# Interleaving input statistics with the prefix-sum loop, and four staging buffers for the slot weights

### Which function is being tuned?

```python
# per batch element, x is [4096, 1024]
x = x + layernorm(cummean(layernorm(x)))          # softmax of a causal mask of zeros = running mean
h = gelu(concat[layernorm(x), slot_mean] @ w1 + b1)
logits = (h @ w2 + b2) / (abs(tau) + 0.1)         # 64 slots
alpha = softmax over the top 8 logits, scattered to 64 slots
si = (alpha.T @ layernorm(x)) / alpha.sum(0)      # 64 x 1024
r, z, n = GRU gates from si @ Wih.T and S @ Whh.T
S_new = (1 - z) * n + z * S
q, k, v = S_new @ wq, S_new @ wk, S_new @ wv      # wq, wk: 1024 x 256; wv: 1024 x 1024
y = layernorm(S_new + softmax(q k.T / 16) v)
slot_values = y @ wvp
x = x + layernorm(alpha @ slot_values @ wo)       # computed as alpha @ (slot_values @ wo)
```

### Which lines change?

In the prefix-sum stage the statistics of group g come right ahead of pairs 2g and 2g + 1 in VectorE's order, instead of all ahead of pair 0. ScalarE takes the square root of group g at tile 4g of its loop, after the square root of the pair and the carry of that step. In the slot stage wst has four quarters, and a chunk is loaded when TensorE has finished with the chunk four before it.

```diff
-            for pr in range(NPAIR):
-                if pr >= 1:
...
+                for pr in (2 * g, 2 * g + 1):
+                    if pr >= 1:
+                        v.wait_ge(sSSG, V(("sq2", pr - 1), 0))
+                        val["pC", pr - 1] = post(SM_S2, SM_B2, SM_G2, SM_MC, 2 * (pr - 1), 2, sco=44)
+                    v.wait_ge(sCS, 2 * pr + 2)
+                    for j in (2 * pr, 2 * pr + 1):
+                        VBN(bn6c[:, j * 12:j * 12 + 6], pcs[j % 3][:, 0:DH])
+                        val["bn6c", pr] = VBN(bn6c[:, j * 12 + 6:j * 12 + 12], pcs[j % 3][:, DH:D])
+                    val["cC", pr] = combine(SM_MC, SM_VC, bn6c, 2 * pr, 2, c_e2[:, 2 * pr:2 * pr + 2])
...
-            for g in range(NG):
-                sc.wait_ge(sSVG, V(("cA", g), 0))
-                val["sq1", g] = SACT(SC(SM_G1, 4 * g, 4), SC(SM_VX, 4 * g, 4), AF.Sqrt)
+            pass
             for j in range(NT + 3):
...
                     val["cv", sb_i] = SACT(carry[:], ptot[0:1, :], AF.Identity)
+                if j % 4 == 0 and j < NT:
+                    g = j // 4
+                    sc.wait_ge(sSVG, V(("cA", g), 0))
+                    val["sq1", g] = SACT(SC(SM_G1, 4 * g, 4), SC(SM_VX, 4 * g, 4), AF.Sqrt)
                 if j < NT:
                     sc.wait_ge(sSVG, V(("pA", j // 4), 0))
...
-            wst = sb4("wst", [P, 2 * D], BF16)
+            wst = sb4("wst", [P, 4 * D], BF16)
...
-                        if k >= 2:
-                            s.wait_ge(sWSc, k - 1)
-                        s.dma_start(out=wst[:, (dc % 2) * D:(dc % 2) * D + wdt],
+                        if k >= 4:
+                            s.wait_ge(sWSc, k - 3)
+                        s.dma_start(out=wst[:, (dc % 4) * D:(dc % 4) * D + wdt],
                                     in_=w_hbm.rearrange("(c p) q -> p c q", p=P)[:, dc, :]).then_inc(sems[dc], 16)
```

More of the change, by code:

```diff
@@ L839, in _ @@
                         t.wait_ge(sems[dc], 16)
-                        wc = wst[:, (dc % 2) * D:(dc % 2) * D + DQ]
+                        wc = wst[:, (dc % 4) * D:(dc % 4) * D + DQ]
                         for qc in range(2):
@@ L906, in _ @@
                     t.wait_ge(semWS[dc], 16)
-                    wc = wst[:, (dc % 2) * D:(dc % 2 + 1) * D]
+                    wc = wst[:, (dc % 4) * D:(dc % 4 + 1) * D]
                     for h in range(2):
```

### Where does the old version spend its time?

One profiled execution on the slowest core, in us unless ns is written; L12 is line 12 of the kernel. 1 busy time (PEld: TensorE's weight loads), 2 busy tenths in 40 slices (PEclk: granted clock), 3 DMA queues, 4 the chain that ended last, 5 costly groups with the idle time before them and its releaser, 6 DMA issues.

```text
span 878.7 us, 7011 instructions; the slowest of 8 cores (868.1 to 878.7 us)
## 1 busy us (share of the span) xinstructions
PE 358.2 (41%) x1737; PEld 129.4 (15%) x1737; DVE 343.3 (39%) x1049; ACT 274.9 (31%) x344; POOL 163.2 (19%) x91
## 2 busy tenths in 40 slices
PE   0000015565556635788683146641123474222220
PEld 0000000000000002434342132221111111000000
DVE  0007873332333256564511005560020201888883
ACT  0000015345543444665833017730001100333332
POOL 2001002344324440000000010000000000655564
PEclk9999999997555555978985555555555575555555
DMA  7996998999970002000003530025523132224324
GB/s 195 253 275 176 118 120 95 120 115 100 120 96 0 0 1 37 1 1 1 1 1 72 108 73 1 1 36 111 109 56 96 49 96 72 97 96 164 123 96 191
DMA packets 69287, 76.29 MB, mean 87 GB/s; under 512 B 53216, under 2 KB 57312, under 8 KB 68640
## 3 DMA queue, kind: packets, MB, share of 16 engines
q0 software_dynamic: 4800, 22.25, 22.4%
q1 hardware_dynamic: 64448, 53.60, 21.2%
HBM read 68.72 MB, written 36.70 MB: 120 GB/s over the span
## 4 chain that ended last, share of the span: by engine, by line
PE 30%; DVE 30%; DMA 13%; issue 9%; ACT 8%; another core or an unknown queue 8%; DVEq 1%; POOLq 0%; ACTq 0%; POOL 0%; SPq 0%
DVE bn6x L192 11%; PE p_h L562 8%; DVE tmp L173 6%; DVE bn6c L192 5%; DMA whhT<-whh_bf 5%; DMA whhT<-wih_bf 4%; PE pcs L404 4%; PE pcs L412 3%; ACT x1b L207 2%; PE p_si L676 2%; PE ptot L416 2%; PE pcs L408 2%; PE p_xt L592 1%; PE p_gi L799 1%
## 5 line engine op out<-in xcount | busy, mean ns | idle before, releaser
L207 ACT ACTIVATE stat<-stat 128x2 f32<-128x2 f32 (+1 forms) x64 | 13.1, 204 | 309.2 <-DVE stat L184 307.3
L430 POOL TENSOR_TENSOR sb_x<-anb,sb_x 128x1024 f32<-128x1024 f32 x32 | 74.3, 2339 | 170.3 <-ACT anb L207 170.3
L1156 POOL TENSOR_TENSOR sb_x<-fnb,sb_x 128x1024 f32<-128x1024 f32 x32 | 74.2, 2337 | 78.0 <-ACT fnb L207 78.0
L404 PE MATMUL pcs<-x1b,s_tri 128*128 128x512 bf16 x64 | 32.8, 615 | 133.8 <-ACT x1b L207 133.8
L192 DVE BATCH_NORM_STATS2 bn6c<-pcs 128x6 f32<-128x512 f32 x64 | 39.9, 686 | 119.3 <-PE pcs L412 114.8
L192 DVE BATCH_NORM_STATS2 bn6x<-sb_x 128x6 f32<-128x512 f32 x128 | 77.5, 680 | 0.0
L562 PE MATMUL p_h<-x3t,sb_w1a 128*128 128x512 bf16 x256 | 72.1, 452 | 12.2 <-DVE bn6x L192 7.9
L1107 PE MATMUL p_f<-sb_sv,sb_alphaT 64*128 64x512 bf16 x64 | 31.8, 607 | 83.7 <-ACT fnb L207 76.2
L207 ACT ACTIVATE x2bf<-sb_x,stat 128x1024 bf16<-128x1024 f32 x32 | 36.4, 1137 | 54.8 <-PE p_at L682 54.8
L207 ACT ACTIVATE x3b<-sb_x,stat 128x1024 bf16<-128x1024 f32 x32 | 37.9, 1233 | 46.0 <-DVE stat L173 27.1
L192 DVE BATCH_NORM_STATS2 bn6x<-p_f 128x6 f32<-128x512 f32 x64 | 39.9, 686 | 18.8 <-PE p_f L1107 18.5
(11 more groups left out here) (170 smaller groups left out, 523.3 us busy)
## 6 DMA issues: line engine op xcount, KB each, us to landing
sb_x<-x SPq DMA_DIRECT2D x8, 2048.0 KB, 38.6
out<-sb_x SPq DMA_DIRECT2D x8, 2048.0 KB, 6.6
whh_bf<-Whh POOLq DMA_DIRECT2D x1, 6144.0 KB, 60.5
wih_bf<-Wih POOLq DMA_DIRECT2D x1, 6144.0 KB, 117.4
wv_bf<-wv POOLq DMA_DIRECT2D x1, 2048.0 KB, 145.0
wvp_bf<-wvp POOLq DMA_DIRECT2D x1, 2048.0 KB, 164.1
wo_bf<-wo POOLq DMA_DIRECT2D x1, 2048.0 KB, 178.5
wst<-wv_bf SPq DMA_DIRECT2D x8, 256.0 KB, 2.7
```

What stands on the lines that cost most here:

```text
L207: lambda: s_.activation(out, in_, func, bias=bias, scale=scale, accum_out=accum))
L404: ins = t.matmul(b[:, h * DH:(h + 1) * DH], c_tri[:], x1t[:, h * DH:(h + 1) * DH], start=True, stop=(j == 0))
L430: g.tensor_tensor(sb_x[:, j * D:(j + 1) * D], anb[:, (j % 3) * D:(j % 3 + 1) * D], sb_x[:, j * D:(j + 1) * D], op=OP.add).then_inc(sX2, 1)
L1156: g.tensor_tensor(sb_x[:, j * D:(j + 1) * D], fnb[:, (j % 4) * D:(j % 4 + 1) * D], sb_x[:, j * D:(j + 1) * D], op=OP.add).then_inc(sX5, 1)
```

### How long did it take before?

| what | value |
|---|---|
| time, median of 3 runs | 875.35 us (875.06 to 876.32) |
| the profiled execution | 880.27 us, span 878.7 us (slowest core; the cores span 868.1 to 878.7 us) |
| busy in the span | PE 358.2 us (41%), DVE 343.3 us (39%), ACT 274.9 us (31%), POOL 163.2 us (19%) |
| largest shares of the chain that ended last | PE 30%, DVE 30%, DMA 13%, issue 9%, ACT 8% |
| input statistics, DVE bn6x<-sb_x, L192 | 128 in all, both stages, 77.5 us |
| router products, PE p_h, L562 | 256 in all, 72.1 us |
| mean granted TensorE clock of the core | 0.677 |

### Faster or slower?

New time over old: 0.9654, so faster.

The changed kernel takes 844.15 us (843.17 to 847.02, 8 runs) where the kernel before took 875.04 us (872.73 to 876.32, 8 runs). The ratio is 0.9654, with a 95% interval of 0.9638 to 0.9670, so it is 30.9 us faster. Its profiled execution took 844.03 us, with a span of 842.5 us.

The account below looks back on a forecast made before the run. The prediction took serial chains, not a full engine, to bound the prefix-sum and slot stages. From 875.4 us it took off 7 for interleaving, 19 for wv, wvp and wo, and 8 for wq and wk: 841 us, range 834 to 850.

Parts of the forecast that it names:

- the interleaving would hide almost nothing: Prefix-sum stage: seven 7.0 us statistics blocks move into the pair loop's chain, covering only ScalarE's square root and carry copy.
- Its size, 7 us: Prefix-sum stage: interleaving saves 1.0 us at each of seven group boundaries, 1.15 us less a short wake-up: 7 us.
- wq and wk would give about 8 us: Slot stage: products too short to hide a 1.88 us transfer, but four come per wait; about 8 of 13.1 us go.
- wv, wvp and wo would give 19 us: Slot stage: four buffers give a wv chunk 3.1 us to land against 2.72; of 21.7 us of transfers 19 go.
- The milder miss: Slot stage: four transfers in flight share bandwidth, so each lands later; no size or chance of its own given.
- The feared loss, half clock over the router's products: Router's 256 products: low clock shifted onto them, 72.1 us becoming about 113, 882 us in all; slower had chance 0.02.

### Why was the prediction right, and where its terms were off?

**The main cause.** The kernel became 30.9 us faster (875.04 to 844.15 us), and 28 to 29 us of that are the four staging buffers: with them alone the kernel took 850.89 us beside 878.96 before and 846.77 with the whole change, and on another chip 851.32 beside 880.29 before. Before, TensorE waited for a reload about once in two weight chunks of the slot stage, 28.6 us in all on the median core; now up to four loads are in flight, and it waits 8.1 us. Its products there also take less time, 36.5 us instead of 42.5, at a granted clock of 0.65 instead of 0.56. Together that is the 26.4 us by which the stage fell, from 88.7 to 62.3. The interleaving brings the rest: 4.1 us on top of the buffers, and 3.8 us alone (876.47 beside 880.29; by the ratio 0.9945, 4.8 us).

**That the interleaving would hide almost nothing: right.** The prediction said that the seven blocks of statistics move into the pair loop's chain and cover only the carry copy and the square root. The prefix-sum stage fell by 5.9 us of 265. With the same statistics placed one pair earlier, in VectorE's wait for the products, it fell by 40.3 us more and the kernel took 804.61 us beside 880.29 before. So the order in which VectorE and ScalarE come to the block keeps it on the chain, and not the amount of work.

**Its size, 7 us, was 1 us too large.** The prediction took 1.0 us for each of the seven boundaries at which a block now stands. From the chain of waits in order of time (start us, us, what), of the kernel before:

```profile
120.68 4.86 DVE bn6x L192 x8
127.07 1.22 ACT x1b L207
...
137.19 1.22 ACT x1b L207
...
310.49 1.23 ACT x1b L207
```

and of the kernel after:

```profile
68.89 4.86 DVE bn6x L192 x8
76.06 1.25 ACT x1b L207
...
104.76 1.25 ACT x1b L207
...
289.17 1.25 ACT x1b L207
```

Before, fourteen pairs took 310.49 - 137.19 = 173.3 us, 12.38 each, so two of them and a block of 7.00 us make 31.76. After, six groups took 289.17 - 104.76 = 184.41 us, 30.74 each. The boundary is worth 1.02 us as predicted, 7.1 for seven, on the slowest core of each trace. What was overlooked is the start: before, the first x1b came 6.39 us after the last block began, because its group's scale had long been ready, while after it waits 7.17 us for the only block in front. That gives back 0.78 us, and 7.1 - 0.8 = 6.3 us is what these cores show within 0.1 us (from the first input statistics to the router stage's first ones 251.3 before and 244.9 after).

**That wq and wk would give about 8 us: right.** From the first wq to the last wk product the median core took 16.9 us before and 9.4 after, 7.5 less, and 7.3 of them are waits. A chunk's products, 0.28 us, are too short to cover a load of 2.0 us, but up to four loads are now under way at once instead of two.

**That wv, wvp and wo would give 19 us: right in the sum, by luck in its parts.** The stretch of the wv products fell from 13.5 to 7.7 us and that of wvp and wo, with what lies between, from 54.0 to 41.0, together 18.8 us. The prediction took it all from 21.7 us of transfers in the chain, of which 19 would be hidden. But a transfer stands in the chain with its whole length, also while TensorE works on the other half of wst beside it: the one from 673.37 to 676.09 held TensorE up for only 2.08 us. TensorE's waits for these three weights were 15.7 us on the median core, and more than that couldn't be hidden; 13.2 us of them went. The other 5.8 us are a term that the prediction didn't have: from the first wv product on, TensorE was busy for 38.2 us before and 32.4 after, at a granted clock of 0.57 and 0.68.

The transfers weren't hidden as far as the prediction took from the 2.72 us of a load with two in flight. With four in flight a wv chunk lands after 3.4 us on the slowest core (3.0 to 3.6 over the cores, where it was 2.6 to 2.8), and there TensorE still waits 2.2 us for wv and 1.6 for wo. With half the bytes per load the landing took 2.2 us, the wv waits were 0.6 us and the stage 2.5 to 3.1 us shorter. So it is the bytes in flight that lengthen the landing, not the order of issue on SyncE. The milder miss that the prediction named, four transfers that share bandwidth and land later, did occur, and it was small. The Trainium skill, page "DMA: Bandwidth & Descriptors", section "Anatomy of one DMA — SWDGE (gpsimd) path", has a fixed part of about 2.0 us and a part that grows with the bytes, for GpSimd's path. These loads come from SyncE; with 64 KB in 2.0 us and 256 KB in 2.7 to 3.4 they too have a large part that doesn't follow the bytes and a smaller one that does.

That TensorE became faster shows in one product after another. The windows of its wv products (time stretch, then its length and the busy us of PE, PEld, DVE, ACT and POOL, then granted clock, DMA share, GB/s), before and after:

```profile
672.00:687.00 15.00, 8.77 (x18) 1.79 (x18) 0.01 (x1) 0.00 (x0) 0.00 (x0) 0.50 0.39 120
```

```profile
653.00:663.00 10.00, 7.35 (x18) 2.08 (x18) 0.12 (x1) 0.00 (x0) 0.00 (x0) 0.67 0.62 182
```

The same 18 matmuls took 7.35 us at a granted clock of 0.67 where they had taken 8.77 at 0.50, so of the 5.1 us by which this stretch fell on these two cores 3.7 are waits (5.9 to 2.2) and 1.4 are the faster products. Faster products also leave a load less time to land in, so some of the waits that stayed come from them.

**The feared loss, half clock over the router's products: it did not come.** The clock did fall earlier, at about 84 us instead of 209. But over the router's products it was granted at 0.85 before and after, they kept their 450 ns, and the router stage its 130 us.

**What was left out: the output stage is 1.1 us shorter.** Its first four products, in the windows before and after:

```profile
739.20:741.20 2.00, 1.91 (x5) 0.71 (x6) 0.00 (x0) 0.00 (x0) 0.00 (x0) 0.50 0.00 0
```

```profile
703.60:704.80 1.20, 1.12 (x6) 0.54 (x7) 0.00 (x0) 0.00 (x0) 0.00 (x0) 1.00 0.00 0
```

They run at full instead of half clock on all eight cores, 1.03 instead of 1.87 us in the chain, and the first statistics of this stage wait for them. With the buffers alone the output stage is 138.6 us too, with the interleaving alone 139.5, so this gain comes with the buffers. That a denser TensorE raises the grant is argued from these rows and doesn't hold throughout: with half the bytes per load TensorE waited still less in the slot stage, and yet on seven of eight cores these four products took 1.6 to 1.9 us, and the output stage 139.6. What sets the clock at this place stays open.

### What carries over to other kernels?

Moving independent work into a loop hides it only if each engine's order reaches it while that engine would wait: here the block right before the tile that needs it saved 6 us, and one pair earlier 46. Before deepening a ring of buffers, count how long the engine stands idle for the loads, not how long the loads are in the chain (here 15.7 us beside 21.7 for the three wide weights), and compare the landing time with the work of the chunks in flight, but allow for landings that grow with what is in flight (2.7 us with two, up to 3.4 with four). A stage whose waits vanish may also get more of TensorE's faster clock, here 6.0 of the stage's 26.4 us, which brings the next wait forward.

### What did the runs show of the hardware that was not expected?

With the statistics one pair earlier, a multiplication of 128 x 4 numbers on VectorE took 2.04 us where it takes 0.15 with GpSimd idle. It began at 120.44, while GpSimd was in the second of two additions that ended at 117.82 + 4.65 = 122.47, and it ended at 120.44 + 2.04 = 122.48. Both operations read two tensors from SBUF (the multiplication the same one twice). The Trainium skill, page "SBUF — State Buffer", section "Who interferes with whom", says that a VectorE instruction with two SBUF inputs contends with a GpSimd instruction that reads SBUF, that their shared ports are an exclusive lock, and that the order of issue decides who blocks; the trace agrees, with ends 0.01 us apart. VectorE's statistics, with one input, kept their 0.6 us each beside the same additions.

All seven blocks of that kernel have such a multiplication of 2.04 or 2.05 us. Nor is it new there: in the output stage of the kernel before, and of the changed one, the same multiplication takes 2.1 us in 15 of 16 pairs, beside GpSimd's additions (at 758.12 in the kernel before, until 760.23, with two additions from 755.57 to 760.20). All 48 such multiplications of the kernel before take 36.6 us in all, and such operations (DVE tmp L173) have 6% of its chain. No run took these stalls away, so what they cost the kernel is not shown.
